# A second place for slice b of the spread fields, and another order of the load queue

**Profiler page.** How to read it: one execution, slowest core, us unless ns; L and a number is a source line. 1 busy time by engine, 2 the same in 40 slices (tenths; PEclk the granted TensorE clock), 3 DMA queues, 4 the chain that set the end, 5 groups by cost and what they waited for, 6 DMA issues and landing times.

```text
span 1299.9 us, 13930 instructions
## 1 busy us (share of the span) xinstructions
PE 1229.8 (95%) x3892; PEld 727.0 (56%) x3892; DVE 1074.2 (83%) x630; ACT 625.3 (48%) x610; POOL 974.2 (75%) x484
## 2 busy tenths in 40 slices
PE   2769999999999999999999999999999999999999
PEld 1436555555556555556565555555555555655655
DVE  1659889888888988898889888888888888898882
ACT  1325445445545544455554445454544544554473
POOL 6278887787888887887888777798787778874440
PEclk9879999999999999999999999999999999999999
DMA  7946787666678766666787666678666667876610
GB/s 177 225 109 189 207 225 197 184 172 185 182 215 226 208 189 190 182 191 178 222 226 200 185 176 184 174 215 225 200 188 181 172 191 204 226 212 184 184 29 1
DMA packets 70222, 240.74 MB, mean 185 GB/s; under 512 B 16891, under 2 KB 33819, under 8 KB 50086
## 3 DMA queue, kind: packets, MB, share of 16 engines
q1 hardware_dynamic: 59974, 238.01, 65.3%
q0 software_dynamic: 10240, 2.64, 2.3%
HBM read 236.71 MB, written 3.87 MB: 185 GB/s over the span
## 4 chain that ended last, share of the span: by engine, by line
DMA 32%; issue 19%; PE 18%; DVE 12%; SPq 11%; POOL 5%; ACT 1%; DVEq 0%; ACTq 0%; POOLq 0%
DMA x_rot<-x_rows 17%; DMA x_spread<-x_rows 15%; DVE prod L485 11%; SPq L394 8%; PE ps L648 7%; POOL pool_lo L279 3%; POOL gathered L293 3%; PE ps L653 2%; PE ps L655 2%; PE ps L654 2%; DVE own_lo L493 2%; SPq L381 1%; SPq L377 1%; SPq L390 1%; PE ps L638 0%
## 5 line engine op out<-in xcount | busy, mean ns | idle before, releaser
L485 DVE TENSOR_TENSOR prod<-x_spread,ps 128x2048 f32<-128x2048 f32 (+1 forms) x352 | 719.5, 2089 | 102.3 <-DMA x_spread<-x_rows 66.3
L279 POOL TENSOR_TENSOR pool_lo<-prod,pool_hi 128x2048 fp32r<-128x2048 f32 x128 | 585.9, 4577 | 202.7 <-ACT pool_hi L749 202.1
L648 PE MATMUL ps<-prod,w_sb 128*128 128x512 f32 (+1 forms) x1408 | 640.1, 599 | 28.9 <-DVE prod L485 28.5
L648 PEld LDWEIGHTS ps<-prod,w_sb 128*128 128x128 f32 (+1 forms) x1408 | 265.0, 191 | 315.9 <-issue 262.8
L749 ACT ACTIVATE pool_hi<-prod 128x2048 fp32r<-128x2048 f32 x128 | 245.1, 1915 | 374.0 <-DVE prod L485 373.8
L293 POOL DMA_INDIRECT gathered<-table,rows_sb x320 | 338.6, 1058 | 84.9 <-issue 76.8
L653 PE MATMUL ps<-pool_lo,w_hi 128*128 128x512 f32 x512 | 235.3, 460 | 11.6 <-POOL pool_lo L279 11.6
L655 PE MATMUL ps<-pool_hi,w_hi 128*128 128x512 f32 x512 | 201.4, 393 | 0.0
L654 PE MATMUL ps<-pool_hi,w_lo 128*128 128x512 f32 x512 | 200.8, 392 | 0.0
L485 DVE TENSOR_TENSOR prod<-x_rot,ps 117x1536 f32<-117x1536 f32 x64 | 128.7, 2020 | 57.6 <-DMA x_rot<-x_rows 51.8
L749 ACT ACTIVATE own_hi<-prod 117x1536 fp32r<-117x1536 f32 x64 | 108.9, 1701 | 108.5 <-DVE prod L485 108.5
(11 more groups left out here) (57 smaller groups left out, 509.9 us busy)
## 6 DMA issues: line engine op xcount, KB each, us to landing
x_spread<-x_rows SPq DMA_DIRECT2D x288, 256.0 KB, 8.7
x_spread<-x_rows SPq DMA_DIRECT2D x128, 512.0 KB, 8.0
x_rot<-x_rows SPq DMA_DIRECT2D x32, 936.0 KB
x_rot<-x_rows SPq DMA_DIRECT2D x32, 702.0 KB
x_spread<-x_rows SPq DMA_DIRECT2D x32, 384.0 KB
x_spread<-x_rows SPq DMA_DIRECT2D x64, 192.0 KB
x_rep<-x_rows SPq DMA_DIRECT2D x32, 234.0 KB
gathered<-table,rows_sb POOLq DMA_INDIRECT x320, 2.9
```

Source lines behind the costliest of these rows:

```text
L279: nc.gpsimd.tensor_tensor(pool_lo[:, i, 0:end - first, :], prod[:, slot(t, unit), 0:end - first, :], pool_hi[:, i, 0:end - first, :].bitca ...
L485: last = nc.vector.tensor_tensor(prod[0:rows, slot(t, unit), c - first:c - first + m, :], left(rows, c, m), right(rows, c, m), ALU.mult)
L648: mm = nc.tensor.matmul(out_ps, w_native[rows, c - native_first, :], prod[rows, slot(t, unit), c - first, :], start=begin, stop=finish)
```

**Timings so far.**

| | before |
|---|---|
| median of 3 runs | 1295.58 us (1295.34 to 1296.25) |
| profiled execution, its own time / span | 1301.74 / 1299.9 us |
| mean granted clock of TensorE | 0.989 |
| busy: PE, PEld | 1229.8 us (95%), 727.0 us (56%) |
| busy: DVE, ACT, POOL | 1074.2 us (83%), 625.3 us (48%), 974.2 us (75%) |
| DMA queue q1, share of the 16 engines | 65.3% |
| moved by all DMA, over the span | 240.74 MB, 185 GB/s |
| chain that ended last, by engine | DMA 32%, issue 19%, PE 18%, DVE 12%, SPq 11% |
| loads of b, a, c, d: each | two of 256 KB, one of 512 KB |
| loads of the rotations: each tile | 936.0, 702.0 and 234.0 KB |

**Reference program.**

```python
e = stack([tbl_f[ids[:, f]] for f in range(39)], axis=1)      # 1024 x 39 x 16
x0 = xk = e
for idx, (W, b) in enumerate(((w0, b0), (w1, b1), (w2, b2))): # 128 outputs each
    z = relu(einsum('bhd,bkd,hks->bsd', x0, xk, W) + b[None, :, None])
    if idx != 2:
        xk = z[:, :64, :]
        direct.append(z[:, 64:, :])
    else:
        direct.append(z)
logit = sum(concatenate(direct, axis=1), axis=-1)             # 1024 x 256
h = concatenate([logit, dense_ctx], axis=1)                   # 1024 x 272
h = maximum(h @ W_top1 + b_top1, 0.0)
h = maximum(h @ W_top2 + b_top2, 0.0)
return h @ W_top3
```

**Change tried.**

`x0_spread` has four more chunks, a second place for slice b. Tiles of even number have their b in the new place (`EVEN_B`), tiles of odd number in the old one. Slice b of tile t + 2 is loaded in turn t, after the rotations, into the place that layer 2 of tile t has left; b of tile 1 is loaded ahead of the loop. The order of the queue in a turn is now: a, c, d, e for tile t + 1, rotations of t + 2, b of t + 2, and then the write of the rows of tile t + 3 (before: of t + 2, at the turn's start). The loads of `ctx_sb` and `wt1c_sb`, ahead of the loop before, stand behind the last slices, and their tiles now share memory with what the loop used. VectorE's loop over turns holds two turns, one for each parity.

```diff
+EVEN_B = C1
-                nc.sbuf_tensor("x0_spread", [P, C1, TILE], F32))
+                nc.sbuf_tensor("x0_spread", [P, C1 + UNIT, TILE], F32))
...
-            def load_spread(t, letter):
+            def load_spread(t, letter, half):
                 c, end = SPREAD[letter]
+                shift = EVEN_B - c if letter == "b" and half == 0 else 0
...
-                    sp.dma_start(x0_spread[rows, c:end, :],
+                    sp.dma_start(x0_spread[rows, c + shift:end + shift, :],
...
-            def reload_spread(t, letter):
-
+            def reload_spread(t, letter, half):
+
+                ahead = 2 if letter == "b" else 1
                 sp.wait_ge(prod_ready, count(FORMED, t, "2" + letter))
-                load_spread(t + 1, letter)
+                load_spread(t + ahead, letter, (half + ahead) % 2)
...
-            def reload_rotations(tile, half):
+            def reload_rotations(tile, half, turn):
                 sp.wait_ge(x0_written[half], 8 * WRITES * (tile - half + 2))
+                sp.sem_inc(rows_in_hbm, 1)
+                sp.wait_ge(prod_ready, count(FORMED, turn, "0b"))
                 load_rotations(tile)
...
-            sp.wait_ge(prod_ready, count(FORMED, START, "0b"))
-            reload_rotations(1, 1)
-
-            def reload(t, half):
-                write_x0(t + 2, half)
-                for letter in SPREAD:
-                    reload_spread(t, letter)
-                reload_rotations(t + 2, half)
-
-            with sp.Fori(0, TILES - 3, 2) as t:
-                for half in range(2):
-                    reload(t + half, half)
-            for letter in SPREAD:
-                reload_spread(TILES - 2, letter)
+            reload_rotations(1, 1, START)
+            sp.wait_ge(x0_written[1], 16 * WRITES)
+            load_spread(1, "b", 1)
+            write_x0(2, 0)
+
+            def reload(t, half, write=True):
+                for letter in "acde":
+                    reload_spread(t, letter, half)
+                reload_rotations(t + 2, half, t)
+                reload_spread(t, "b", half)
+                if write:
+                    write_x0(t + 3, 1 - half)
+
+            with sp.Fori(0, TILES - 5, 2) as t:
+                reload(t, 0)
+                reload(t + 1, 1)
+            reload(TILES - 4, 0)
+            reload(TILES - 3, 1, write=False)
+            for letter in "acde":
+                reload_spread(TILES - 2, letter, 0)
+            for i in range(3):
+                sp.dma_start(ctx_sb[CTX * i:CTX * (i + 1)], ctx_t).then_inc(top_loaded, 16)
+                sp.dma_start(wt1c_sb[CTX * i:CTX * (i + 1)], wt1[2 * P:, :]).then_inc(top_loaded, 16)
...
-            def form(t, tile, unit, x, half=None):
+            def form(t, tile, unit, x, place=None, half=None):
...
-                shift = SPREAD[letter][0] - UNITS[unit][1]
+                shift = (EVEN_B if letter == "b" and place == 0 else SPREAD[letter][0]) - UNITS[unit][1]
...
-            with dve.Fori(0, TILES - 1) as t:
+            def turn(t, half):
...
+            with dve.Fori(0, TILES - 2, 2) as t:
+                turn(t, 0)
+                turn(t + 1, 1)
+            with dve.Fori(TILES - 2, TILES - 1) as t:
+                turn(t, 0)
```

More of the change, by code:

```diff
@@ L157, in tower @@
         z = sb("z", [P, 2, BATCH])
-        ctx_sb = sb("ctx_sb", [3 * CTX, BATCH])
         wt1_sb = sb("wt1_sb", [P, 2, H1])
-        wt1c_sb = sb("wt1c_sb", [3 * CTX, H1])
         wt2_sb = sb("wt2_sb", [P, M1, H2])
@@ L190, in tower @@
         h1_lo1 = sb("h1_lo1", [P, M1, BANK], F32R)
+        ctx_sb = sb("ctx_sb", [3 * CTX, BATCH])
+        wt1c_sb = sb("wt1c_sb", [3 * CTX, H1])
         h1_hi, h1_lo = (h1_hi0, h1_hi1), (h1_lo0, h1_lo1)
@@ L224, in tower @@
         rep_ready = sem("rep_ready")
+        rows_in_hbm = sem("rows_in_hbm")
         rot_loaded = {unit: sem("rot_loaded_" + unit) for unit in ("0a", "0b")}
@@ L411, in _ @@
             for letter in SPREAD:
-                load_spread(0, letter)
+                load_spread(0, letter, 0)
             write_x0(1, 1)
-            for i in range(3):
-                sp.dma_start(ctx_sb[CTX * i:CTX * (i + 1)], ctx_t).then_inc(top_loaded, 16)
-                sp.dma_start(wt1c_sb[CTX * i:CTX * (i + 1)], wt1[2 * P:, :]).then_inc(top_loaded, 16)
             for dst, src in ((wt1_sb[:], wt1[0:2 * P, :].rearrange("(c p) n -> p c n", p=P)),
@@ L521, in form, with form_first @@
                     dve.wait_ge(spread_loaded[letter], (64 if letter == "e" else 48) * (tile + 1))
-                shift = SPREAD[letter][0] - UNITS[unit][1]
+                shift = (EVEN_B if letter == "b" and place == 0 else SPREAD[letter][0]) - UNITS[unit][1]
                 products(t, unit, C1_ROWS, lambda rows, c, m: x0_spread[0:rows, c + shift:c + shift + m, :],
                          same(x), half)
-            def form_first(t, tile):
+            def form_first(t, tile, place):
                 form(t, tile, "2a", x2, half=0)
-                form(t, tile, "2b", x2)
+                form(t, tile, "2b", x2, place)
                 form(t, tile, "2a", x2, half=1)
@@ L546, in _ @@
             for unit in ("1a", "1b", "1c", "1d"):
-                form(START, 0, unit, x1)
+                form(START, 0, unit, x1, 0)
             low_parts(START, "1c")
@@ L552, in _ @@
             dve.wait_ge(pool_lo_ready, 1)
-            with dve.Fori(0, TILES - 1) as t:
+            def turn(t, half):
                 layer0(t, t + 1)
                 dve.wait_ge(x2_ready, 2 * (t + 1))
-                form_first(t, t)
+                form_first(t, t, half)
                 form(t, t, "2c", x2)
@@ L560, in _ @@
                 dve.wait_ge(x1_ready, 2 * (t + 2))
-                form(t, t + 1, "1a", x1)
+                form(t, t + 1, "1a", x1, 1 - half)
                 form(t, t + 1, "1b", x1)
@@ L591, in _ @@
             dve.wait_ge(x2_ready, 2 * TILES)
-            form_first(END, last)
+            form_first(END, last, 1)
             for unit in ("2d", "2c", "2e"):
```

**Effect.** New time over old: 1.0108, so slower.

| | before | after |
|---|---|---|
| median of 16 runs | 1295.72 us (1287.57 to 1309.44) | 1309.13 us (1304.45 to 1318.34) |
| ratio, 95% interval | | 1.0108 (1.0082 to 1.0135) |
| profiled execution, its own time / span | 1301.74 / 1299.9 us | 1304.45 / 1302.2 us |
| mean granted clock | 0.989 | 0.988 |
| busy PE / DVE / POOL | 1229.8 / 1074.2 / 974.2 us | 1229.2 / 1070.2 / 972.6 us |

The change cost 13.4 us between the medians. The two profiled executions differ by less, because the one of before is longer than its median and the one of after is the shortest of its 16; they serve to see where a turn's time lies, not to measure the difference.

What follows compares the result with a forecast made beforehand. It took TensorE as nearly full in the loop, held up a little each turn by a ring through the load queue. 1.0 us a turn over 31 turns plus perhaps 1 us at the head: 1295.6 - 32 = 1264 us, range 1254 to 1279.

Steps and rivals of the forecast that it cites:

- The slices' waits go: VectorE's 56.1 us of waits for slices in 200 to 1200 us: slice a comes about 3.7 us sooner; c, d, e have more slack.
- The rotations no longer queue behind a fifth slice, so the wait before 0b goes: Load queue, each turn: with slice b moved behind the rotations, VectorE's 1.57 us wait before unit 0b goes.
- The queue itself doesn't bind: Load queue: about 25 us of transfers fit in a turn of 37.25 us, at an estimated full rate of about 283 GB/s.
- What TensorE can gain, 1.0 us a turn: TensorE's weight loads: shorter waits for products and for GpSimd's low parts give 1.0 us a turn, 31 us over 31 turns.
- the waits for products: TensorE's weight loads: of 29.9 us waited, 21 us remain without plain spacing, 0.8 us a turn; this goes nearly whole.
- those for GpSimd's low parts: TensorE's weight loads: of 16.6 us waited, 10 us remain without spacing, 0.35 us a turn; perhaps a third to a half goes.
- The way to the other side that was named, the write of rows holding back the next turn's slices: Turn's end: the write waits for GpSimd's gathers, delays slices a to e 1 us or more; about 1310 us; slower 0.03.
- the head: Ahead of the loop's 31 turns: a gain of perhaps 1 us.

**Why the prediction was wrong.**

The main cause: slice b's 1 MB was issued straight behind the rotations, is moved at the same time as they are, and makes the last of them land 2.0 us later (9.17 instead of 7.21 us after the end of slice e, the last slice ahead of them). The next turn's first products need those rotations (the last ones are for unit 0b, the second unit of layer 0), and TensorE is held up with VectorE there. With the same 1 MB issued only once those products are formed, and the rest as changed, the kernel took 1274.4 us, a ratio of 0.981 (0.975 to 0.987) to the kernel before; as changed it is 1.0108 (1.0082 to 1.0135).

The prediction was 1264 us: the slices' waits go, the rotations land sooner, TensorE gets back 1.0 us a turn. Point by point:

- **The slices' waits go: right.** Without b at the head of the burst VectorE's wait for slices fell from 56.1 to 9.0 us in the thousand from 200 to 1200 us. It takes the shorter burst, not the second place: with b a turn ahead, yet first of the turn, the wait was 56.3 us and the ratio 0.9991 (0.9955 to 1.0027).
- **The rotations no longer queue behind a fifth slice, so the wait before 0b goes: this step failed.** The prediction put b behind the rotations and took for granted that what is issued later can't delay what is issued sooner. It does: 1 MB that nobody reads, put behind the rotations of an otherwise unchanged order, moved their end from 7.27 to 9.12 us after e and the time from 1302.06 to 1353.9 us. In the kernel after, that took back the whole of what the step had promised, and more. The rotations were in fact issued sooner in the turn: e, which stands ahead of them, went out 21.03 us after the start of 0b's product, against 22.60 us before. But this wasn't a shorter queue. Slice e isn't issued before VectorE has formed the last unit that reads the old e, unit 2e, and the queue before stood idle until then: 615.66 + 7.42 = 623.08 us is the end of one burst's issue, and e follows at 630.56 us. What came sooner was unit 2e, because VectorE no longer waited for slices on the way to it.
- **"The queue itself doesn't bind", since 25 us of transfers fit in a turn of 37 us: true of the turn and of no use.** In the stretch from the end of e to the end of the rotations the DMA engines were busy 70% before and 95% after. The average share of 65.3% said nothing of that stretch.
- **What TensorE can gain, 1.0 us a turn: right in size once nothing is put behind the rotations, and in part by luck.** From the end of e in turn 3 to that in turn 31 a turn took (1240.6 - 188.3) / 28 = 37.58 us before and (1211.0 - 185.5) / 28 = 36.62 us with b issued when 0b is formed, 0.96 us less. The forecast had 0.8 us from the waits for products and up to 0.2 us from those for GpSimd's low parts. The first, with the plain spacing of 0.24 us taken off each, fell from 21 to 3 us in the thousand, 0.7 us a turn. The second didn't fall (16.6 and 17.9 us). Where the remaining 0.3 us come from wasn't traced. The kernel after took (1243.0 - 182.0) / 28 = 37.89 us a turn.
- **The way to the other side that was named, the write of rows holding back the next turn's slices, didn't happen:** in one turn the last piece of the write was issued at 607.80 us and slice a, the next load, at 617.61. Its time, 1310 us, came out only by luck, for another reason.

Why only 0.3 us a turn is lost in the two profiles, when the rotations land 2.0 us later: the same change gave most of it back within the turn. In the mean of 26 turns, from one product of 0b to the next, slice e was issued 1.57 us sooner, took 0.14 us longer, the rotations ended 1.88 us later after it, and the next 0b followed 0.16 us closer: together 0.29 us more. The two parts were also seen alone. With 1 MB behind the rotations and no shorter burst a turn was 1.65 us longer, 51 us over 31 turns (51.8 measured). With the shorter burst and b held back it was 1.03 us shorter. At the head the profiled kernel after was ahead: it ended e of turn 3 at 182.0 us against 188.3, and lost that and 2.4 us more in the 28 turns behind it. The prediction had allowed 1 us for the head; what gave the 6.3 us wasn't tried.

TensorE's clock fell more often as well, but the turns don't show a cost of it. In the longest case TensorE had no product for 3.35 us, and just after it began again its granted clock was half (1.2 GHz) for 3.4 us:

```profile
912.78 2.29 DVE L498 TENSOR_TENSOR prod<-x_rot,ps 117x2048 f32<-117x2048 f32 x1 [3.94 <-DMA x_rot<-x_rows]
...
915.12 5.40 PE L668 MATMUL ps<-prod,w_sb 117*128 117x512 f32 x8 [3.35 <-DVE prod L498]
...
915.70:919.10 3.40, 3.40 (x6) 1.32 (x5) 3.40 (x3) 0.00 (x0) 0.00 (x0) 0.50 0.00 0
```

(The last line is a stretch of its own; 0.50 is the granted clock.) From 110 to 1230 us the profile after has six such stretches, the one before two, that with b held back none, and that with 1 MB more behind the rotations 51.0 us of them. The six turns after with a fall took 38.08 us, the 23 others 38.01, and in all six slice e was issued 20.9 us after 0b, as in most others: what TensorE lost there doesn't show in the turn. Nor does GpSimd set the time, though the chain that ended last in the profile after runs over it (POOL 52%): the same GpSimd work fits in turns of 36.62 us when b is held back.

The rest of the change is acquitted: with one place for b, loaded first of the turn, and the doubled loop, the larger tile, the layout, the late write of rows and the late context loads kept, the ratio was 1.0027 (0.9992 to 1.0062).

How b gets ahead is seen in part. The landings of one turn after, one for each piece of a load (us; each load of b counts 16, the rotations of 0b only 13, with one entry at the time of issue for the rest):

```
0b's rotations   606.0 606.1 606.2 606.3 606.5 606.7 606.7 607.0 607.0 607.0 607.6 608.2 608.9
b, first nine    603.6 603.7 603.7 604.8 605.7 605.7 605.8 606.5 606.5
b, the other 39  607.9 to 612.3
```

The rotations, 117 partitions as 39 fields by 3 groups, land in 13 pieces and b's three loads in 16 each. Nine landings of b, three pieces of three loads, are complete while the 13 are still under way, and in none of 31 turns had more than nine pieces of b landed before the first of the 13. That fits three engines which the rotations leave free and which begin b at once; the trace doesn't name the engines. The Trainium skill says why 13: in "DMA: Bandwidth & Descriptors", section "Why a DMA increments its semaphore by 16 and not by 1", a load is split over the largest number up to 16 that divides both sides' slowest dimensions, and 13 divides 39 and 117; the sequencer writes the rest of the count at once. The 13 landings and the early entry agree with it. Three of 16 pieces are only 0.20 of the 0.70 MB, so the 13 engines too move b before the last of them is through with the rotations, which fits their spread of 2.9 us from first to last here. How the 2.0 us divide between b on the free engines, b on engines that are done early, and each packet's longer time (518 instead of 410 ns for 8 KB) stays open.

**What to carry to other kernels.**

A load that nobody is waiting for can still delay the load in front of it: before a prefetch is put at the end of a burst, ask whether what it follows is the critical transfer, and if so hold it back by a semaphore until that transfer's reader has run. If a transfer's issue is held by a wait of its own, taking bytes off the queue ahead of it helps only through what it waits for; count its issue from the start of the turn, not on the clock of two traces. Read the DMA share in the stretch between the critical issue and its landing, not over the turn.

**What the runs showed of the hardware.**

- Loads issued in order on one queue weren't done in order: 7 of 48 landings of b came before the first of the 13 of 0b's rotations in the turn read, and in the mean over 26 turns 15.7 of the 48 came before the last of the 13.
- With the two overlapping, an 8 KB packet took 518 ns in the mean, and 410 ns in the same stretch before, at 2.23 MB in 9.17 us against 1.53 MB in 7.21 us. The rate rose from 212 to 243 GB/s: the engines' free share was real, but it wasn't free for those who waited.
- A load of 117 partitions shaped 39 x 3 landed in 13 pieces, where loads of 64 and 32 partitions landed in 16. With nothing behind the rotations the DMA share from the end of e to their end was 0.70.
- TensorE's granted clock went to half for 3.4 us just after TensorE had been without work (3.35 us in the case shown). A wait of 1.65 us, with one place for b, had no fall behind it. The turns with a fall were no longer than the others (38.08 and 38.01 us).
